# A three-level windowed attention with experts: scores for seven head groups taken from K and Q in place, score tiles over two PSUM banks

## The chip, the cores and the metric

The kernel runs on all 8 cores of one Trainium2 chip, each with one sequence of the batch (1024 tokens of 256 numbers, f32). The cores don't talk to each other. The metric is device time in microseconds (us) of the slowest core. The kernel before takes 368.02 us, the median of 3 runs (367.09 to 368.23).

## What is computed

```
x = x + attn(layernorm(x))         # three levels, window widths 128, 256, 512, each overlapping the last by 64
x = x + experts(layernorm(x))      # 8 experts of 128 hidden units, top 2 by sqrt(softplus(logit)), and a shared one

def _mha(x, Win, bin_, Wout, bout):               # for one window, 8 heads of 32
    q, k, v = split(x @ Win.T + bin_)
    attn = softmax(q @ k.T / sqrt(32))
    return (attn @ v) @ Wout.T + bout

for level in range(3):
    stride = chunk - 64
    outs = [_mha(cur[:, i:i + chunk], *params[level]) for i in range(0, L, stride)]
    cur = concatenate(outs)[:, :L];  chunk *= 2
```

A level's output is cut to the tokens that the next one needs, so level 0 has 7 windows of 128, level 1 has 4 of 256, and level 2 has 2 of 512.

## The kernel before, in words

**Units and heads.** Each level is cut into two *units* of up to 512 queries (4 and 3 windows, 2 and 2, 1 and 1), and each unit into two *head groups* hg of four heads. Numbered 4·level + 2·unit + hg, there are twelve head groups, h0 to h11. Every operation has a tuple: ("ST", 2, 1, 0, ...) belongs to level 2, unit 1, head group 0, that is h10.

**Operations of a head group.** K and Q project the keys and queries of four heads into one PSUM bank: six matmuls in three passes (values are split into a rounded high part and a low rest, fp32r). ScalarE writes the high part and VectorE the low one into `pack`, with head g at partitions 32g to 32g+31 (L700, L807). V projects the values. S (L1061) takes for one head the score rows of up to 512 columns from `pack`, high parts alone, and VectorE takes the row maxima of that bank (L815). MT (L1069) transposes the maxima, VectorE writes their negatives in two parts `nm` (L822, L825). ST (L1083) computes the real scores minus the maximum, keys down and queries across. It contracts 98 rows: three times 32 rows (high·high, high·low, low·high) and two rows of ones against `nm`. So K and Q must first be *stacked* by DMA from `pack` into `stacked` (12 DMAs for both head groups of a unit, L545), and `nm` by 2 more (L552). ScalarE takes exp into `probs` (L719). PS and PV (L1106) sum the probabilities and weight the values, four heads side by side in 32 columns each. INV (L837 to L841) and NORM (L850, L852, and on GpSimd L641) divide. In level 0, S and ST have 128 columns a matmul, in level 1 256, in level 2 512.

**Order.** One list, `plan`, gives the order of all operations, and each engine walks it and takes what is its own; no engine but TensorE's weight loads goes out of order. ST items alternate between two banks, `st` and `st1b`, so one is filled while the other is exponentiated. `ahead` lists K, Q, V, S and MT of the next unit, `spaced` spreads them between the ST items of the unit now running, and PS and PV of a step follow one step behind. SyncE walks the same list: at Q of hg 1 it issues the 12 stacking DMAs of the unit, at MT the 2 of `nm`, at "PX" (level 1) the loads of x and of the second expert weights.

**Experts.** Fills (starred in no list, but separate tuples) are preparation of folded weights (PT, PB, PC) in levels 0 and 1, and from the last unit on the expert work of the first token group: LN (F1, FN), transposes (T2), router (LG, LT), top 2 (TP), log1p series and square root (LP on VectorE, L946 to L963, CW on GpSimd, L664 to L672), CT (transposes of the combine weights, waits for CW), CB, W1, W2. After the last ST some 74 us of expert work remain.

## Time and profile before

| | |
|---|---|
| median of 3 runs | 368.02 us (367.09 to 368.23) |
| the profiled execution | 367.32 us |
| its span (first to last instruction, slowest core) | 365.5 us |
| the other cores' spans | 359.4 to 365.1 us |
| mean granted TensorE clock, all cores | 0.879 to 0.896 |
| PE busy / DVE / ACT / POOL | 89% / 54% / 35% / 15% of the span |
| DMA of `stacked<-pack` | 72 issues of 256 KB, 6.1 us to landing |

### The profile page before, as it was taken

What the parts mean: (1) busy time and instruction counts of PE and PEld (TensorE: products, weight loads), DVE (VectorE), ACT (ScalarE), POOL (GpSimd) and SP (SyncE); (2) the same over time, 40 slices, a digit from 0 to 9 for tenths busy, and PEclk for the clock granted to TensorE, in tenths of its full rate; (3) what the DMA queues carried; (4) which work ended last, traced back from release to release, by engine and by line L of the source; (5) the groups of instructions that cost most, each with busy time, mean ns of one, the idle gap of its engine ahead of it and who ended that gap; (6) DMA issues with size and microseconds to landing.
All of it is one profiled execution on the core that took longest, in us unless ns stands there. A gap on an engine that the chain in (4) does not pass through costs nothing.

```text
span 365.5 us, 5402 instructions; the slowest of 8 cores (359.4 to 365.5 us)
## 1 busy us (share of the span) xinstructions
PE 325.2 (89%) x2018; PEld 212.8 (58%) x2018; DVE 196.4 (54%) x447; ACT 126.4 (35%) x234; POOL 54.0 (15%) x65
## 2 busy tenths in 40 slices
PE   7298998999699975699896999989989999999896
PEld 3198676587597541555544643325355487878685
DVE  1462336566512795075862348773474638939270
ACT  1230343331024620232133444444657406334150
POOL 1810001100000001000101000931230222030400
PEclk9787798996659965578586999999999999999999
DMA  6829788019642947149200194000000000000000
GB/s 153 269 47 216 144 176 173 4 35 213 123 111 44 215 93 212 35 93 208 46 2 4 38 213 96 2 4 0 2 1 2 1 2 30 0 31 2 29 0 29
DMA packets 16268, 28.28 MB, mean 77 GB/s; under 512 B 3005, under 2 KB 10867, under 8 KB 16243
## 3 DMA queue, kind: packets, MB, share of 16 engines
q1 hardware_dynamic: 16243, 27.94, 34.1%
q8 instruction: 16, 0.26, 0.3%
q14 instruction: 9, 0.07, 0.1%
HBM read 7.78 MB, written 1.05 MB: 24 GB/s over the span
## 4 chain that ended last, share of the span: by engine, by line
PE 60%; DVE 13%; issue 12%; DMA 5%; SPq 3%; POOL 3%; ACT 3%; POOLq 0%; DVEq 0%; ACTq 0%
PE f L1010 10%; PE a L1010 9%; PE sum L1106 7%; PE o L1106 7%; PE st L1083 5%; DVE mx L815 5%; PE st1b L1083 5%; PE a L1061 3%; PE f L1061 3%; SPq L545 3%; DMA bouts_sb<-bout 2%; DMA stacked<-pack 2%; PE a L1211 2%; PE f L1147 2%; POOL cw L664 2%
## 5 line engine op out<-in xcount | busy, mean ns | idle before, releaser
L719 ACT ACTIVATE probs<-st 128x512 f32<-128x512 f32 (+2 forms) x55 | 32.2, 585 | 67.6 <-PE st L1083 67.3
L815 DVE TENSOR_REDUCE mx<-f 128x1 f32<-128x512 f32 (+3 forms) x58 | 37.1, 674 | 20.4 <-PE a L1061 10.7
L641 POOL TENSOR_TENSOR xt_lo<-o_n,xt_hi 128x512 fp32r<-128x512 f32 (+2 forms) x12 | 14.2, 1179 | 206.5 <-DVE xt_hi L852 206.5
L719 ACT ACTIVATE probs<-st1b 128x512 f32<-128x512 f32 (+2 forms) x55 | 32.1, 583 | 32.8 <-PE st1b L1083 32.8
L815 DVE TENSOR_REDUCE mx<-a 128x1 f32<-128x512 f32 (+3 forms) x54 | 34.9, 673 | 14.0 <-PE a L1061 11.7
L1083 PE MATMUL st<-stacked 98*128 98x256 f32 (+2 forms) x92 | 30.2, 397 | 11.4 <-issue 10.5
L1083 PEld LDWEIGHTS st<-stacked 98*128 98x128 f32 x92 | 16.4, 208 | 33.8 <-issue 18.1
L1106 PE MATMUL o<-probs,v_sb 128*32 128x512 f32 (+4 forms) x368 | 35.1, 457 | 1.0 <-ACT probs L719 1.0
L1106 PE MATMUL sum<-probs,ones 128*32 128x512 f32 (+4 forms) x368 | 35.5, 461 | 0.5 <-ACT probs L719 0.5
L1083 PE MATMUL st1b<-stacked 98*128 98x256 f32 (+2 forms) x92 | 29.0, 385 | 0.0
L1061 PE MATMUL a<-pack 32*128 32x256 f32 (+2 forms) x84 | 26.0, 415 | 3.1 <-DVE mx L815 2.4
L1061 PE MATMUL f<-pack 32*128 32x128 f32 (+2 forms) x100 | 24.4, 396 | 1.1 <-DVE mx L815 0.9
L1083 PEld LDWEIGHTS st1b<-stacked 98*128 98x128 f32 x92 | 16.3, 211 | 10.9 <-issue 9.5
L972 DVE SCALAR_TENSOR_TENSOR late<-late 128x256 f32<-128x256 f32 x36 | 15.1, 420 | 11.3 <-ACT late L765 11.1
L1061 PEld LDWEIGHTS a<-pack 32*128 32x128 f32 x84 | 12.8, 202 | 13.6 <-DVE mx L815 7.1
L664 POOL TENSOR_TENSOR cw<-sp,half 128x16 f32<-128x16 f32 x4 | 11.6, 2900 | 54.7 <-DVE sp L963 54.7
L1061 PEld LDWEIGHTS f<-pack 32*128 32x128 f32 x100 | 12.5, 200 | 11.2 <-issue 5.0
L807 DVE SCALAR_TENSOR_TENSOR pack<-f,bcol,pack 128x512 fp32r<-128x512 f32 x8 | 6.0, 750 | 19.5 <-ACT pack L700 19.5
L1147 PE MATMUL f<-late 128*128 128x512 f32 (+1 forms) x32 | 14.5, 602 | 1.2 <-DVE pack L807 0.7
L1010 PE MATMUL f<-xt_hi,wl_hi 128*128 128x448 f32 (+3 forms) x24 | 10.9, 454 | 4.5 <-DVE xt_lo L799 4.5
L1106 PEld LDWEIGHTS o<-probs,v_sb 128*32 128x32 f32 x368 | 9.4, 117 | 9.3 <-issue 5.4
L807 DVE SCALAR_TENSOR_TENSOR pack<-a,bcol,pack 128x512 fp32r<-128x512 f32 x8 | 6.0, 751 | 14.4 <-ACT pack L700 14.4
(249 smaller groups left out, 641.5 us busy)
## 6 DMA issues: line engine op xcount, KB each, us to landing
stacked<-pack SPq DMA_DIRECT2D x72, 256.0 KB, 6.1
late<-winT SPq DMA_DIRECT2D x3, 768.0 KB, 7.9
late<-rw SPq DMA_DIRECT2D x2, 512.0 KB, 6.0
late<-x SPq DMA_DIRECT2D x1, 1024.0 KB, 8.1
late<-rw SPq DMA_DIRECT2D x1, 1024.0 KB, 10.5
out<-late SPq DMA_DIRECT2D x4, 256.0 KB, 2.2
late<-woutT SPq DMA_DIRECT2D x3, 256.0 KB, 7.4
probs<-x SPq DMA_DIRECT2D x1, 512.0 KB, 6.2
```

What stands on the lines that cost most here:

```text
L545: sy.dma_start(stacked[32 * r:32 * r + 32, :, u, g, :, :].bitcast(F32), pack[32 * g:32 * g + 32, kp:qp + 1:qp - kp, :, :]).then_inc(stack_ ...
L641: gp.tensor_tensor(xt_lo[:, hg, u * BANK:u * BANK + cu], o_n[:, 0:cu], xt_hi[:, hg, u * BANK:u * BANK + cu].bitcast(F32), ALU.subtract)\
L664: gp.tensor_tensor(cw[:, 0, :, :], sp[:, 5, :, :], half[:, :, :], ALU.pow).then_inc(cw_c, 1)
L719: ac.activation(dst, src, ACT.Exp, scale=SCALE).then_inc(exp_done, 1)
L807: ve.scalar_tensor_tensor(per_window(pack[:, lo, hg, 0:n], l, u).bitcast(F32R), windows(bk[:, :], l, u), bias, per_window(pack[:, hi, hg, ...
L815: ve.tensor_reduce(mx[:, u, m0:m0 + len(tiles)], bk[:, 0:len(tiles) * levels[l].width].rearrange("p (t k) -> p t k", t=len(tiles)), AX_X, ...
L972: ve.scalar_tensor_tensor(tanh, tanh, 1.0, hs[:, e, :], ALU.add, ALU.mult).then_inc(t1_done, 1)
L1010: last = te.matmul(dst, a(k), c(k), start=(n == 0), stop=(n == 3 * KD - 1))
L1061: last = te.matmul(bk[:, t * lev.width:(t + 1) * lev.width], pack[rows, Q_HI, hg, j * P:(j + 1) * P].bitcast(F32R), pack[rows, K_HI, hg, c ...
L1083: last = te.matmul(st_bank[(k - 1) % 2][:, c * lev.width:(c + 1) * lev.width], kst[u][:, g, hg, c0 + kt * P:c0 + (kt + 1) * P], qst[u][:, ...
L1106: last = te.matmul(dst[32 * g:32 * g + 32, col:col + qv], v_sb[:, u, j, 32 * h:32 * h + 32] if kind == "PV" else ones[:, :], pr[:, g, 0:qv ...
L1147: last = te.matmul(bk[:, 0:cn], wout_st[l - 1][:, k, m * P:(m + 1) * P], win_st[l][:, k, c0:c0 + cn], start=(k == 0), stop=(k == KD - 1))
```

## The change

**Two heads at once.** S becomes SP: one item takes the score rows of two heads into two neighbouring banks (up to 128x1024), the matmuls alternating between the heads, and VectorE reduces both in one instruction. The 112 S items become 56 SP items. ST also becomes an item of two heads over two banks (`st`, 128x1024), and ScalarE takes one exp over both. The 110 exps become 56. The two banks are now one buffer: an ST waits for the exp of the ST just before it (it waited for the last but one).

**In place.** For the head groups in TILED (all of level 0, and h4, h6 and h8) nothing is stacked: ST multiplies K and Q where they lie, with 32 rows a head, in three passes and a fourth with one row of ones against the negative maxima, so four matmuls a head where one stood. Their maxima go through a padded tile `mx0`, four transposes, and one copy by ScalarE (`nm0`) instead of two VectorE instructions and two DMAs. Only h5, h7, h9, h10 and h11 are stacked, each head group by 12 DMAs of half the size, at its own Q; two slots take turns, and the DMAs of a group wait (`slot_free`) for the last ST of the group two before it.

**Order.** The spreading by prices is gone. A *cell* is one "burst" of a head group, 512 columns for each of four heads: ST of two heads, then A and a (other work and an SP), the sums PS of the cell before; ST of the other two, B and b, PV of the cell before, C. There are 28 cells: one each for h0 to h3, two each for h4 to h7, four each for h8 to h11. Banks are given out by least recent use.

```diff
+    def cell(k, A=(), a=(), B=(), b=(), C=()):
+        l, u, hg, n = cells[k]
+        before = sums()
+        half = before.index("|") if before else 0
+        plan.extend([("ST", l, u, hg, n, 0)] + list(A) + room(k, ROOMS[0]) + list(a) + before[:half])
+        plan.extend([("ST", l, u, hg, n, 1)] + list(B) + room(k, ROOMS[1]) + list(b) + before[half + 1:] + list(C))
+        ends = n == len(levels[l].bursts(u)) - 1
+        owed.extend([("PS", l, u, hg, n)] + ([("INV", l, u, hg)] if ends else []) + ["|"]
+                    + [("PV", l, u, hg, n)] + ([("NORM", l, u, hg)] if ends else []))
...
+    cell(7, A=V[1, 1][:1], a=S[1, 1, 0][2:3], B=V[1, 1][1:], b=S[1, 1, 0][3:], C=one("MT", 1, 1, 0))
+    cell(8, a=S[1, 1, 1][:1], b=S[1, 1, 1][1:2])
+    cell(9, a=S[1, 1, 1][2:3], B=one("K", 2, 0, 0), b=S[1, 1, 1][3:], C=one("MT", 1, 1, 1) + one("Q", 2, 0, 0))
+    cell(10, A=one("K", 2, 0, 1), a=S[2, 0, 0][:1], b=S[2, 0, 0][1:2], C=S[2, 0, 0][2:3])
+    cell(11, A=one("Q", 2, 0, 1), a=S[2, 0, 0][3:4], B=V[2, 0][:1], b=S[2, 0, 0][4:5], C=S[2, 0, 0][5:6])
...
+    more = {13: (fill(("PWO",)), fill(("PX",))), 15: ([], one("K", 2, 1, 0)), 16: (one("Q", 2, 1, 0), []),
+            17: (one("K", 2, 1, 1), []), 18: (one("Q", 2, 1, 1), V[2, 1][:1]), 19: (V[2, 1][1:], [])}
+    for h in ((2, 0, 0), (2, 0, 1), (2, 1, 0), (2, 1, 1)):
+        k = at[h]
+        then = {(2, 0, 0): (2, 0, 1), (2, 0, 1): (2, 1, 0), (2, 1, 0): (2, 1, 1)}.get(h)
+        pairs = S[then] if then else []
+        for n in range(4):
+            A, B = more.get(k + n, ([], []))
+            if k + n == FIRST_OUT:
+                A, B = [("OP", 0)], [("OP", 2)]
+            cell(k + n, A, pairs[2 * n:2 * n + 1], B, pairs[2 * n + 1:2 * n + 2],
+                 one("MT", *then) if then and n == 3 else ())
+    sums_now()
+    plan.append(("HOOK", None))
+    plan += [("OP", t) for t in range(out_tiles // 2, out_tiles, 2)]
+    plan.append(("HOOK", None))
...
+TILED = (0, 1, 2, 3, 4, 6, 8)
...
+            if op[0] == "SP":
+                b = min((b for b in ring if b % 2 == 0), key=lambda b: (max(used[b], used[b + 1]), b))
+                mine = (b, b + 1)
+            else:
+                b = min(ring, key=lambda b: (used[b], b))
+                mine = (b,)
...
+        def packed(h):
+            return pack01[:, h - 2, :, :] if h in (2, 3) else pack[:, h % 2, :, :]
...
+        def last_st(h):
+            return max(n for o, n in st_no.items() if number(*o[1:4]) == h)
+
+        def slot_free(eng, h):
+
+            i = stacks.index(h)
+            if i:
+                eng.wait_ge(st_ready, last_st(stacks[i - 2] if i > 1 else 3))
+
...
+                if kind == "Q" and number(*op[1:]) in stacks:
+                    h = number(*op[1:])
                     sy.wait_ge(a_dve, a_dve_no[op])
+                    slot_free(sy, h)
                     for r, (kp, qp) in enumerate(STACKED):
                         for g in range(4):
-                            sy.dma_start(stacked[32 * r:32 * r + 32, :, u, g, :, :].bitcast(F32),
-                                         pack[32 * g:32 * g + 32, kp:qp + 1:qp - kp, :, :]).then_inc(stack_in[u], 16)
...
+                if kind == "MT" and number(*op[1:]) in stacks:
+                    h = number(*op[1:])
                     sy.wait_ge(a_dve, a_dve_no[op])
                     for r in range(2):
-                        sy.dma_start(qst[u][96 + r:97 + r, :, :, :].bitcast(F32),
-                                     nm[:, u, r, :]).then_inc(rows_in[u], 16)
...
+                    if h - 2 in stacks:
+                        act.wait_ge(stack_in[slot(h - 2)], STACK * (earlier(h - 2) + 1))
+                    elif h > 5:
+                        act.wait_ge(st_ready, last_st(h - 2))
...
+                    act.wait_ge(st_ready, st_no[op])
+                    if pair == 0:
+
+                        wait(act, pv_done, k - 2)
+                    ac.activation(both(probs[:, (k - 1) % 2, pair * 2 * BANK:(pair + 1) * 2 * BANK]), both(st[:, :]),
+                                  ACT.Exp, scale=SCALE).then_inc(exp_done, 1)
...
+                    ve.tensor_reduce(cols,
+                                     bk.rearrange("p (g t k) -> p g t k", g=2, k=lev.width)[:, :, 0:n, :],
...
+                if kind == "SP":
+                    _, l, u, hg, c, p = op
+                    lev, pk = levels[l], packed(number(l, u, hg))
                     pe.wait_ge(hi_done, hi_no[("Q", l, u, hg)])
-                    for t, j in enumerate(score_tiles(l, u, c)):
+                    for t, j in enumerate(lev.chunks(u)[c]):
                         c0 = j * P // lev.width * lev.width
-                        last = te.matmul(bk[:, t * lev.width:(t + 1) * lev.width],
-                                         pack[rows, Q_HI, hg, j * P:(j + 1) * P].bitcast(F32R),
-                                         pack[rows, K_HI, hg, c0:c0 + lev.width].bitcast(F32R), start=True, stop=True)
+                        for i in range(2):
+                            rows = slice(32 * (2 * p + i), 32 * (2 * p + i) + 32)
+                            last = te.matmul(bk[:, i * BANK + t * lev.width:i * BANK + (t + 1) * lev.width],
+                                             pk[rows, Q_HI, j * P:(j + 1) * P], pk[rows, K_HI, c0:c0 + lev.width],
+                                             start=True, stop=True)
...
+                    wait(pe, exp_done, k - 1)
+                    for s, (w, kt) in enumerate(lev.bursts(u)[b]):
+                        c0, qv = w * lev.width, lev.queries(lev.units[u][w])
+                        keys, at_q = slice(c0 + kt * P, c0 + (kt + 1) * P), slice(c0, c0 + qv)
+                        if h in stacks:
+
+                            for i in range(2):
+                                c = i * BANK + s * lev.width
+                                last = te.matmul(st[:, c:c + qv], stacked[0:98, slot(h), 0, 2 * p + i, keys],
+                                                 stacked[0:98, slot(h), 1, 2 * p + i, at_q], start=True, stop=True)
+                            continue
+
+                        for n, (kp, qp) in enumerate(STACKED):
+                            for i in range(2):
+                                g, c = 2 * p + i, i * BANK + s * lev.width
+                                rows = slice(32 * g, 32 * g + 32)
+                                te.matmul(st[:, c:c + qv], packed(h)[rows, kp, keys], packed(h)[rows, qp, at_q],
+                                          start=(n == 0), stop=False)
+                        for i in range(2):
+                            g, c = 2 * p + i, i * BANK + s * lev.width
+                            last = te.matmul(st[:, c:c + qv], ones_r[32 * g:32 * g + 1, :],
+                                             nm0[32 * g:32 * g + 1, h % 4, at_q], start=False, stop=True)
```

SyncE, its queue of DMAs from the loads of x and weights (at PX) to the outputs. `stacked<-pack` are the stacking DMAs, `stacked<-nm` those of the maxima. Before:

```order
L579 DMA b_st<-late 18x256
L580 DMA b_st<-late 9x256
L586 DMA late<-x 128x8x256
L587 DMA late<-rw 128x8x256
L588 DMA late<-sw 128x256
L552 DMA stacked<-nm 1x32x128 x2
L545 DMA stacked<-pack 32x2x1024 x12
L552 DMA stacked<-nm 1x32x128 x2
L545 DMA stacked<-pack 32x2x1024 x12
L552 DMA stacked<-nm 1x32x128 x2
L592 DMA out<-late 128x2x256 x4
```

and now:

```order
L603 DMA b_st<-late 18x256
L604 DMA b_st<-late 9x256
L610 DMA late<-x 128x8x256
L611 DMA late<-rw 128x8x256
L612 DMA late<-sw 128x256
L576 DMA stacked<-nm 1x16x128 x2
L569 DMA stacked<-pack 32x2x512 x24
L576 DMA stacked<-nm 1x16x128 x4
L616 DMA out<-late 128x2x256 x4
```

Where batches of stacking and maxima took turns, two batches (h10, then h11) now stand ahead of the maxima of h10, and the second batch waits for the last ST of h9.

TensorE, where one head group's (before: one unit's) last ST gives way to the next's first in level 2. The transpose of the maxima is `<-ident,mx`. Before:

```order
L1083 MATMUL st<-stacked 128x512
L1069 MATMUL f<-ident,mx 32x128
L1083 MATMUL st1b<-stacked 128x512
L1106 MATMUL o<-probs,v_sb 32x512 x4
L1106 MATMUL sum<-probs,ones 32x512 x4
L1106 MATMUL o<-probs,v_sb 32x512 x4
L1083 MATMUL st<-stacked 128x512
```

and now (from h10 to h11):

```order
L1121 MATMUL gen<-ident,mx 16x128
L1154 MATMUL st<-stacked 128x512 x2
L1186 MATMUL sum<-probs,ones 32x512 x4
L1154 MATMUL st<-stacked 128x512 x2
L1186 MATMUL o<-probs,v_sb 32x512 x4
```

The ST and three groups of sums that stood between the transpose and the next unit's first ST now stand behind that ST, which directly follows the transpose.

VectorE, in the first cell of h11. The `sp` rows are the log1p series (LP), the STREAM_TRANSPOSE to STREAM_TRANSPOSE rows are INV, the last row takes what CT transposed. Before:

```order
L954 TENSOR_SCALAR sp<-sp 128x16
L958 SCALAR_TENSOR_TENSOR sp<-sp 128x16 x6
L961 SCALAR_TENSOR_TENSOR sp<-sp 128x16
L963 SCALAR_TENSOR_TENSOR sp<-lgp,sp 128x16
L837 STREAM_TRANSPOSE o_n<-sum 128x512
L839 RECIPROCAL rcol<-o_n 128x16
L841 STREAM_TRANSPOSE rinv<-rcol 128x512
L850 TENSOR_TENSOR o_n<-o,rinv 128x512
L852 CAST xt_hi<-o_n 128x512
L966 CAST ct<-f 27x256
```

and now:

```order
L880 STREAM_TRANSPOSE o_n<-sum 128x512
L882 RECIPROCAL rcol<-o_n 128x16
L884 STREAM_TRANSPOSE rinv<-rcol 128x512
L989 TENSOR_SCALAR sp<-sp 128x16
L991 RECIPROCAL sp<-sp 128x16
L993 SCALAR_TENSOR_TENSOR sp<-sp 128x16
L995 SCALAR_TENSOR_TENSOR sp<-sp 128x16
L997 TENSOR_SCALAR sp<-sp 128x16
L1001 SCALAR_TENSOR_TENSOR sp<-sp 128x16 x6
L1004 SCALAR_TENSOR_TENSOR sp<-sp 128x16
L1006 SCALAR_TENSOR_TENSOR sp<-lgp,sp 128x16
L893 TENSOR_TENSOR o_n<-o,rinv 128x512
```

INV stood behind the series and now stands ahead of it.

## Rows read from the trace of the kernel before

**Rows 1.** Stretches: us, busy time of each engine, PEclk the granted clock.

```profile
17.40:103.70 86.30, 78.94 (x605) 63.45 (x606) 42.80 (x81) 22.43 (x40) 6.90 (x11) 0.82 0.62 129
103.70:195.60 91.90, 78.17 (x489) 46.30 (x489) 51.81 (x89) 28.14 (x48) 4.67 (x4) 0.74 0.44 98
195.60:291.90 96.30, 91.98 (x520) 43.34 (x519) 53.66 (x134) 49.19 (x92) 22.11 (x16) 0.97 0.17 34
291.90:365.50 73.60, 67.88 (x390) 56.11 (x389) 41.97 (x129) 22.89 (x50) 12.42 (x20) 1.00 0.04 15
...
196.00:200.00 4.00, 3.74 (x10) 2.85 (x10) 0.00 (x0) 1.79 (x4) 0.00 (x0) 0.50 0.00 0
```

**Rows 2.** TensorE's waits in 103.7 to 195.6: us in total, times, longest.

```profile
PE st L1083 <- issue: 9.8, 2, 7.0
PE a L1061 <- DVE mx L815: 2.4, 1, 2.4
```

**Rows 3.** Timeline of TensorE: start, us, line, operands, count.

```profile
22.70 0.67 PE L1061 MATMUL f<-pack 32*128 32x128 f32 x8
...
52.44 0.66 PE L1083 MATMUL st<-stacked 98*128 98x128 f32 x4
...
217.51 1.07 PE L1106 MATMUL sum<-probs,ones 128*32 128x512 f32 x8
218.51 0.50 PE L1083 MATMUL st<-stacked 98*128 98x512 f32 x1
218.94 0.50 PE L1061 MATMUL f<-pack 32*128 32x512 f32 x2
...
261.44 0.50 PE L1083 MATMUL st<-stacked 98*128 98x512 f32 x1
261.77 0.40 PE L1083 MATMUL st1b<-stacked 98*128 98x512 f32 x1
```

**Rows 4.** The chain of waits: a wait, and one projection of six 512-column matmuls.

```profile
142.32 7.02 issue
...
204.19 1.40 PE a L1010 x6
```

**Rows 5.** Timeline of ScalarE: one instruction of 1536 columns and one of 512.

```profile
12.93 1.48 ACT L682 ACTIVATE wl_hi<-late 128x1536 fp32r<-128x1536 f32 x1 [10.92 <-DMA bouts_sb<-bout]
...
245.18 0.60 ACT L719 ACTIVATE probs<-st 128x512 f32<-128x512 f32 x1 [3.22 <-PE st L1083]
```

**Rows 6.** VectorE's reductions, two in a row.

```profile
216.51 1.28 DVE L815 TENSOR_REDUCE mx<-f 128x1 f32<-128x512 f32 x2
```

**Rows 7.** The stacking DMAs: ns min/median/max of an issue; one batch.

```profile
L545 SPq DMA_DIRECT2D stacked<-pack x72: 585/1020/1557, 24.3 to 218.3; - x72
...
207.13 12.38 SPq L545 DMA_DIRECT2D stacked<-pack  x12
```

**Rows 8.** From the transpose of the maxima to the next unit's first ST, level 2.

```profile
240.82 0.27 PE L1069 MATMUL f<-ident,mx 128*32 128x128 f32 x1
...
241.75 1.18 SPq L552 DMA_DIRECT2D stacked<-nm  x2
...
244.68 0.47 PE L1083 MATMUL st<-stacked 98*128 98x512 f32 x1 [0.64 <-issue]
```

**Rows 9.** The `nm` DMAs' time to landing.

```profile
DMA to landing us min/median/max: 2.2/2.2/7.5
```

**Rows 10.** LP, CW, CT and INV on the way to the combine weights.

```profile
259.87 0.18 DVE L946 TENSOR_SCALAR sp<-sp 128x16 f32<-128x16 f32 x1
...
262.72 2.90 POOL L664 TENSOR_TENSOR cw<-sp,half 128x16 f32<-128x16 f32 x1 [9.19 <-DVE sp L963]
...
264.89 0.72 DVE L837 STREAM_TRANSPOSE o_n<-sum 128x512 uint32<-128x512 uint32 x1 [2.25 <-PE sum L1106]
...
266.68 0.69 DVE L850 TENSOR_TENSOR o_n<-o,rinv 128x512 f32<-128x512 f32 x1
...
266.77 0.38 PE L1188 MATMUL f<-ident,cst 128*27 128x128 f32 x2 [0.29 <-POOL cst L672]
```

More of the change, by code:

```diff
@@ L102, in ahead @@
-def ahead(levels, l, u):
-    lev = levels[l]
-    tiles = len(lev.steps(u))
-    values = [("V", l, u, v) for v in range(0, tiles, 2)]
-    out = [(kind, l, u, hg) for hg in range(2) for kind in "KQ"]
-    if u:
-        out, values = out + values, []
-    for hg in range(2):
-        chunks = -(-lev.unit_cols(u) // P // lev.heads_per_item)
-        scores = [("S", l, u, hg, c, g) for c in range(chunks) for g in range(4)]
-        half = len(scores) // 2
-        out += scores[:half] + values[hg:hg + 1] + scores[half:]
-    return out + [("MT", l, u)]
@@ L794, in attn_op @@
                     dve.wait_ge(hi_done, hi_no[op])
-                if kind in ("S", "MT", "OP"):
+                if kind in ("SP", "OP") or kind == "MT" and not by_act(op):
                     bk = bank_of(op)
@@ new lines, in attn_op @@
+                    pe.wait_ge(a_dve, max(a_dve_no[o] for o in a_items if o[:4] == ("SP", l, u, hg)))
+                    h = number(l, u, hg)
+                    if h in TILED:
+                        for t in range(4):
+                            last = te.transpose(bk[:, t * P:(t + 1) * P], mx0[:, h % 4, t:t + P], ident[:, :])
+                    else:
+                        last = te.transpose(bk[0:16, 0:P], mx[:, slot(h), :], ident[:, :])
+                    last.then_inc(a_ready, 1)
```

406 lines of the change are left out of this document (198 added, 208 removed).

## The prediction

> **What bounds the kernel now.** I read the stretches first. They are cut at the first ST of each level and at the end of attention [rows 1]. PE is busy in 79 to 96% of each, so the other engines matter only where PE waits for them. The granted clock tells more: 0.82 in level 0, 0.74 in level 1, 0.97 in level 2, 1.00 in the expert tail. As a mix of the two levels 1.2 and 2.4 GHz, level 1 spends 52% of its 91.9 us, 48 us, at the lower one; 13.7 us of the stretch PE is idle, so some 34 us of work ran at half speed, which cost about 17. Level 0 has 31 us at the lower level, level 2 some 6.
>
> Then PE's waits in level 1 [rows 2]: 9.8 of the 13.7 idle us are two waits of ST for the negative maxima. The longer, 7.02 us [rows 4], has its two DMAs queued behind the loads of x and of expert weights.
>
> Then the timeline, for what a piece of PE work costs at the full clock. A projection streams six 512-column matmuls in 1.40 us, 0.233 each [rows 4]. But one 512-column ST between sums and an S takes 0.43 (218.51 to 218.94), and the sums of four heads 1.00 (217.51 to 218.51) [rows 3]. 512 columns at 2.4 GHz are 0.21, so each change of kind costs some 0.22 beside the streaming. Two ST in a row cost 0.33 each [rows 3]. In level 2 a step with scores is 4 ST, 4 slots of S and two sums: 8 x 0.43 + 2.00 = 5.44 us; one without S is 4 x 0.33 + 2.00 = 3.33. PE is the bound there.
>
> **Two heads at once.** The trace has the case: `x2` at 218.94 is two heads with 512 columns each in one 0.50, and eight 128-column matmuls of two heads take 0.67 [rows 3], so a pair of 128 columns costs (0.67 - 0.22)/4 = 0.11. At 256 columns I take 0.118, half of a 512-column projection matmul. Two heads cost one.
>
> **Level 0.** Before: 14 ST groups of 0.59 (0.66 less overlap [rows 3]) = 8.3 us. Now four groups of 16 pairs (16 x 0.11 + 0.22 = 2.0) and four of 12 (1.6): 14.4, so +6. SP against S gives back some 2, fewer groups of sums 1, and two PCs move to level 1 (two times 768 columns at the sums' 0.78 for 512: 2.3). The work stays about equal. The stacks go, but their landing (some 18 us: 12.4 for the issues [rows 7], 6.1 to landing) was covered by preparation. What is gained are holes: 7.4 us idle, a clock of 0.82; 128-column pairs are paced by their issue and lose little at 1.2 GHz. I take -6 of a possible 0 to -12.
>
> **Level 1.** ST: 32 x 0.43 = 13.8 before; now eight in-place groups (8 x 0.118 + 0.22 = 1.16) and eight stacked (4 x 0.118 + 0.22 = 0.69): 14.8. Sums: 32 x 0.61 = 19.5 against 16 x 1.00, as two steps share one change of kind: -3.5. S and SP: some 30 slots of 0.43 against 20: -4. PCs +2.3. Work about -4. Waits: instead of 9.8 us two waits for DMAed maxima, covered in part by a Q of 1.2 to 1.4 (2.7 each, from 3.8 below), and two for the ScalarE copy (1.3 each): 8.0. The wait behind a long VectorE instruction (2.4 [rows 2]) and its like: -2. Of the 17 us lost to the clock I expect half back, as fewer waits precede: -8. Sum -15, bounds -5 and -24.
>
> **Level 2.** All from rows at the full clock.
> - Work. A stacked cell with SP: 2 x (0.21 + 0.43) for ST, 2 x 0.43 for SP, 2.00 for sums = 4.16, eight of them; an in-place cell (h8) has ST of 4 x 0.21 + 0.22 = 1.07 and takes 5.0, four; h11 has no SP, 3.33, four. 66.7 us against 8 x 5.44 + 8 x 3.33 = 70.1: -3.4.
> - One buffer for ST. The exp of 1024 columns: from 0.60 for 512 and 1.48 for 1536 [rows 5], 1.04, plus 0.14 of hand-over. Behind an ST stand SP and a sum, 1.43, which hide it; in h11 a bare sum of 1.00 leaves 0.2 a half cell, where no expert work stands: +0.6.
> - Waits for the maxima. From the transpose to the next ST are 3.86 us [rows 8]: transpose, two VectorE instructions, two issues, landing. Before, an ST and three groups of sums stood in between and 0.64 was left. Now ST follows directly: 3.5 idle after the transpose and 0.3 ahead of it, where the reduction over two banks (1.28 for two in a row [rows 6]) outlasts PV. At h9 and h11: 2 x 3.8 - 0.6 = +7.0.
> - **The queue of SyncE at h10.** The second batch of 12 stacking DMAs (h11) waits for the last ST of h9, and the maxima of h10 are queued behind it, whose ST follows PV and the transpose. A batch takes 12.38 us to issue, 585 ns at the least for one DMA [rows 7]: 7.0 to 12.4. Halved transfers should issue nearer the low end, as the medians look like a full queue (256 KB a us): 8.5. From first `nm` issue to ST 2.93 [rows 8]; behind PE's last ST stand SP, PV and transpose, 1.7. Stall 8.5 + 2.9 - 1.7 = +9.7, bounds 8.2 (7.0) and 18.9 (12.4, and a landing of 7.5 instead of 2.2 [rows 9]). Queued behind that ST on PE are all of h10 and the experts.
> - **The series behind INV.** LP took 259.87 to 262.72, CW and the casts until CT at 266.77, so 6.9 us [rows 10]. Now INV (1.8, 264.89 to 266.68) comes first and waits for PS of h10's last cell. From that PS: 1.8 + 6.9 = 8.7. PE has until CT only an ST, PV and another ST, with two waits for exp: 2.7. Stall 6.0, less 0.3 before: +5.5, bounds 3 and 7.
> - Clock. After the old wait of 2.79 us at 192.1 the granted clock was 0.50 in 196 to 200 [rows 1]. That restart (2.5 us) falls away, as h8's maxima come by ScalarE. But the waits at h9, h10, h11 and CT, each longer, should bring three or four: +7.5 - 2.5 = +5, bounds 0 and 10.
> - The split of the expert weights (VectorE, 2.6 us), now between h8's first SPs: +1.
>
> Sum of level 2: -3.4 + 0.6 + 7.0 + 9.7 + 5.5 + 5 + 1 = +25.4. The tail keeps its operations: 0.
>
> **Sum.** -6 - 15 + 25.4 = +4.4 on a span of 365.5: 369.9; with the 1.8 around it 371.7. The profiled execution is 0.7 under the median, so 372.4.
>
> **Rivals.**
> - *The clock stays up.* If with fewer waits it keeps near 1.00 until h9, level 0 gives 12 and level 1 24, and the restarts of level 2 fall away too (-2.5 instead of +5): -36 + 17.9 = -18, 350. For it: in the old level 2 it stayed 1.00 in the same kind of work. Against it: both levels still hold PB, whose one-column matmuls stream next to nothing, and level 1 four waits for maxima. It decides once levels 0 and 1 together give over 25 us.
> - *The queue is worse.* A batch as slow as now and a landing behind it: +9, 381. For it: same number of rows a DMA (64). Against it: half the bytes.
> - *VectorE becomes the bound.* Reductions over two banks take 2 x 0.69 and SPs wait for banks: some 52 x 0.14 = +7, 380. Against it: VectorE has some 2.3 us a half cell in level 1, PE 2.9. The Trainium skill, "TensorEngine Tiling (Array Packing)", Performance Considerations, says that packing speeds TensorE up but not the emptying of PSUM, which can become the bound; by that rule this rival would be the likeliest. The trace has VectorE at 52 of 92 us in level 1, so it is not yet.
> - *Pairs don't run at once* (the change doesn't do what it says). Some 300 pair slots would cost double, +41: 413. Against it: the `x2` row.
>
> **Chances.** Forecast (slower) 0.44, worse queue 0.10, VectorE 0.05, pairs 0.02; clock stays up 0.33; the gains of levels 0 and 1 just cancel level 2, within 0.3% (about what a measurement of this kernel can tell from no change), 0.06. The forecast's own range is 367 to 379. Slower 0.60, same 0.06, faster 0.34. The range for 8 in 10 reaches into the clock case and takes in the worse queue: 351 to 385.
>
> **What would show it.** Right: ST of h10's first cell waits 8 to 13 us with SyncE issuing 12 `stacked<-pack` ahead of `stacked<-nm`; ST of h9 and h11 wait 3.5 to 4; CT waits 5 to 6 for GpSimd's `cst`; VectorE's `mx` rows number 56, with some 1.25 us each; level 2 lasts some 120 us. Wrong: level 1 under 70 us at a clock over 0.9, or a batch that issues in the shadow of PE work.

## The result, and the profile after

| | before | after |
|---|---|---|
| time, median | 368.1 us (4 runs, 367.1 to 370.1) | 412.8 us (4 runs, 411.0 to 421.3) |
| ratio | 1 | 1.118, 95% interval 1.109 to 1.126 |
| spans of the eight cores, profiled execution | 359.4 to 365.5 us | 396.1 to 419.6 us |
| level 0, median of the eight cores | 86.4 | 77.6 |
| level 1 | 86.6 | 82.0 |
| level 2 | 92.0 | 144.9 |
| tail | 78.7 | 79.8 |
| levels 0 and 1, fastest and slowest core | 168.6, 177.5 | 154.0, 177.8 |

44.7 us slower, where 4.4 had been forecast. In this table and below, level 0 runs from 17.4 us to the first ST of level 1, level 1 to the first ST of h8, level 2 to the start of the last ST, and the tail to the end, each read on every core and then the median taken. An execution on eight cores is now and then disturbed (some cores longer, at a lower clock), as the profiled one of the changed kernel was (421.3 us), so ratios leave such executions out while medians are over all. I read the changed kernel on core 7, whose span of 396.1 us and clock of 0.845 match the quickest cores of its other executions (395.9 us, 0.845).

TensorE's stretches at those cuts, of the kernel before on core 5 (us, busy us and instructions, granted clock, DMA share, GB/s):

```profile
17.40:102.30 84.90, 77.68 (x603) 0.82 0.63 134
102.30:190.10 87.80, 74.78 (x488) 0.77 0.45 101
190.10:281.90 91.80, 87.51 (x488) 0.96 0.17 36
281.90:360.60 78.70, 72.97 (x425) 1.00 0.04 14
```

And of the changed kernel on core 7, the same columns:

```profile
17.40:93.20 75.80, 73.07 (x759) 0.86 0.16 39
93.20:171.40 78.20, 66.81 (x599) 0.89 0.20 44
171.40:316.30 144.90, 116.83 (x554) 0.72 0.15 38
316.30:396.10 79.80, 73.03 (x425) 1.00 0.04 14
```

Levels 0 and 1 gained on this core what was hoped, and level 2 lost 53 us. Its idle time went from 4.3 to 28.1 us, so +24. A mean clock of 0.72 is a mix of 1.2 and 2.4 GHz with 56% of the stretch, 81 us, at the lower; before it was 7. Had TensorE been busy in all of these, the clock would have cost (81 - 7)/2 = 37. Laid over its busy time, 66.4 us of work fell into the lower clock, before it 6.5, so it cost (66.4 - 6.5)/2 = 30. Idle and clock are the loss.

TensorE's waits on core 7 (us in total, times, longest):

```profile
PE st L1154 <- DMA stacked<-nm: 14.5, 3, 8.2
PE gen L1270 <- POOL cst L702: 6.8, 2, 5.5
PE gen L1121 <- DVE mx L858: 4.8, 5, 1.4
...
PE st L1154 <- issue: 4.3, 2, 2.5
PE st L1162 <- ACT probs L756: 2.4, 3, 1.5
```

The first is h9, h10 and h11 waiting for their rows of maxima: 3.18, 8.22 and 3.11 us. SyncE's own line shows the queue. The 24 stacking issues stand in one row, and the rows of h10 behind them. In [rows 8] the rows of maxima left 0.9 us behind the transpose, here 6.0 behind one at 240.21:

```profile
207.20 1.19 SPq L576 DMA_DIRECT2D stacked<-nm  x2
215.01 31.11 SPq L569 DMA_DIRECT2D stacked<-pack  x24
246.17 1.20 SPq L576 DMA_DIRECT2D stacked<-nm  x2
```

The granted clock through h8 and into h9 (windows of 5 us, core 7, TensorE alone):

```profile
170.00:175.00 5.00, 2.82 (x20) 0.84 0.00 0
175.00:180.00 5.00, 4.31 (x22) 0.50 0.00 0
180.00:185.00 5.00, 5.00 (x26) 0.50 0.32 89
...
200.00:205.00 5.00, 5.00 (x18) 0.50 0.00 0
...
215.00:220.00 5.00, 5.00 (x22) 0.50 0.71 153
220.00:225.00 5.00, 5.00 (x22) 0.74 0.74 161
225.00:230.00 5.00, 5.00 (x30) 1.00 0.01 3
```

This is what the forecast did not have. The clock falls in h8's first two half cells (at 174.9) and stays at 0.50 until h8's last cell (205.6), though TensorE is busy 5.00 of 5.00 us. TensorE's timeline says what it did there (start, us, line, operands, count, idle before):

```profile
171.44 0.96 PE L1162 MATMUL st<-pack 32*128 32x512 f32 x6 [0.73 <-issue]
...
174.32 1.23 PE L1162 MATMUL st<-pack 32*128 32x512 f32 x6 [1.45 <-ACT probs L756]
...
177.09 1.65 PE L1162 MATMUL st<-pack 32*128 32x512 f32 x6 [0.69 <-ACT probs L756]
...
181.38 1.65 PE L1162 MATMUL st<-pack 32*128 32x512 f32 x6
...
185.68 1.64 PE L1162 MATMUL st<-pack 32*128 32x512 f32 x6
```

Two short waits (0.73 and 1.45 us) come before the clock falls and one of 0.69 behind it, then none, and from 177.09 on every group takes 1.65 us where it took 0.96. Four us ahead of h8's first ST, TensorE had also waited 1.60 us for maxima. A half cell is 4.3 us (181.38 to 185.68). h8 lasts 38.3 us on this core, 38.7 in the median. In h9 to h11 the clock is at 0.50 for another 50 us (median of the cores).

### The profile page after: what moved, and what is told of

Read it like the earlier page. It is cut to its first block, busy times and chain, and to the rows that moved or that the text cites. A ratio compares the mean times of both kernels' runs of the same rounds, so it can differ in the third digit from the quotient of the medians.

```text
span 419.6 us, 5851 instructions; the slowest of 8 cores (396.1 to 419.6 us)
## 1 busy us (share of the span) xinstructions
PE 361.0 (86%) x2357; PEld 238.5 (57%) x2357; DVE 192.2 (46%) x389; ACT 124.1 (30%) x187; POOL 51.2 (12%) x67
## 4 chain that ended last, share of the span: by engine, by line
PE 62%; issue 16%; DVE 9%; POOL 3%; DMA 3%; ACT 3%; SPq 3%; POOLq 0%; DVEq 0%
PE gen L1054 15%; PE st L1162 8%; PE sum L1186 7%; PE gen L1229 5%; PE o L1186 5%; PE gen L1107 4%; PE st L1154 4%; DVE mx L858 4%; PE st L1293 3%; PE st L1166 2%; DMA bouts_sb<-bout 2%; POOL cw L694 2%; PE gen L1223 2%; SPq L569 2%; PE st L1054 1%
## 5 line engine op out<-in xcount | busy, mean ns | idle before, releaser
L756 ACT ACTIVATE probs<-st 128x1024 f32<-128x1024 f32 (+2 forms) x56 | 55.2, 986 | 143.9 <-PE st L1154 78.9
L858 DVE TENSOR_REDUCE mx<-gen 128x2 f32<-128x1024 f32 (+3 forms) x55 | 65.6, 1200 | 42.1 <-PE gen L1107 41.0
L1154 PE MATMUL st<-stacked 98*128 98x512 f32 (+2 forms) x80 | 27.7, 449 | 18.7 <-DMA stacked<-nm 14.4
L1162 PE MATMUL st<-pack 32*128 32x128 f32 (+3 forms) x240 | 36.7, 431 | 3.8 <-ACT probs L756 2.4
L1154 PEld LDWEIGHTS st<-stacked 98*128 98x128 f32 x80 | 13.4, 219 | 45.6 <-issue 39.6
L1162 PEld LDWEIGHTS st<-pack 32*128 32x128 f32 x240 | 26.5, 279 | 18.4 <-issue 13.8
L1107 PE MATMUL gen<-pack 32*128 32x256 f32 (+2 forms) x152 | 29.9, 460 | 3.3 <-DVE mx L858 2.1
L1054 PE MATMUL gen<-xt_hi,wl_hi 128*128 128x448 f32 (+3 forms) x44 | 20.4, 463 | 7.2 <-DVE xt_lo L837 5.0
L1293 PE MATMUL st<-late 128*128 128x256 f32 x108 | 25.4, 385 | 1.1 <-ACT probs L756 1.1
L1229 PE MATMUL gen<-late 128*128 128x512 f32 (+1 forms) x32 | 20.8, 807 | 0.0
L1166 PE MATMUL st<-nm,ones_r 1*128 1x128 f32 (+4 forms) x104 | 20.1, 382 | 0.0
```

The lines of the kernel that those rows point to most:

```text
L756: ac.activation(both(probs[:, (k - 1) % 2, pair * 2 * BANK:(pair + 1) * 2 * BANK]), both(st[:, :]), ACT.Exp, scale=SCALE).then_inc(exp_don ...
L858: ve.tensor_reduce(cols, bk.rearrange("p (g t k) -> p g t k", g=2, k=lev.width)[:, :, 0:n, :], AX_X, ALU.max).then_inc(a_dve, 1)
L1054: last = te.matmul(dst, a(k), c(k), start=(n == 0), stop=(n == 3 * KD - 1))
L1107: last = te.matmul(bk[:, i * BANK + t * lev.width:i * BANK + (t + 1) * lev.width], pk[rows, Q_HI, j * P:(j + 1) * P], pk[rows, K_HI, c0:c0 ...
L1154: last = te.matmul(st[:, c:c + qv], stacked[0:98, slot(h), 0, 2 * p + i, keys], stacked[0:98, slot(h), 1, 2 * p + i, at_q], start=True, st ...
L1162: te.matmul(st[:, c:c + qv], packed(h)[rows, kp, keys], packed(h)[rows, qp, at_q], start=(n == 0), stop=False)
```

## The experiments

Theory A, on seeing this: groups of in-place matmuls hold the granted clock down. Theory B: late work and waits bring it down, whatever form the matmuls have. Level 2's length is the number to compare. It varies less between the cores of one kernel (144.0 to 148.2 in the changed one), while levels 0 and 1, which no edit but the one at h8's start touches, vary from core to core by some 20 us and move the time of a kernel by more than some edits do. Each level was read in one profiled execution of each kernel.

**q_late.** In SyncE's stream (the order in words, not code):

```diff
-  h11: 12 stack DMAs, then h10: 2 DMAs of maxima
+  h10: 2 DMAs of maxima, then h11: 12 stack DMAs
```

> SyncE issues the twelve stacking transfers of h11 behind the rows of maxima of h10, not ahead of them; nothing else is changed. Theory A (each wait of TensorE for rows costs its own length and a stretch at the lower clock behind it): the wait of 8.2 us ahead of h10 falls to about 3.1, as at h9 and h11, which still drops the clock, so 5 us less: about 407.5. Theory B (the wait is not SyncE's queue but the transfers' landing): the wait stays 8 and the time 412. The clock in h8 stays at 0.50 under both.

Measured: 414.5 us (6 runs, 402.8 to 416.6); the time tells nothing. Level 2 does: 140.8 for 144.9, and TensorE's waits (core 1):

```profile
PE st L1161 <- DMA stacked<-nm: 9.5, 3, 3.2
```

Three waits of at most 3.2 each: the wait at h10 was SyncE's queue, and theory A's 5 us of wait came; the median core of all runs went from 404.2 to 398.0.

**h8_form.**

```diff
-                        if h in stacks:
+                        if h in stacks or h == 8:
+                            sl = 1 if h == 8 else slot(h)
```

> The scores of h8 with the matmuls of a stacked group (one of 98 rows a head) that read what h7 left in the second buffer; no transfer is added, the maxima of h8 still come by ScalarE and are not used, so what is left out is the right scores of h8 (and its exponentials are scaled to stay finite). Theory A (groups of h8 in place are what keeps the granted clock at 0.50): the clock of h8 is back at 1.00 after one or two half cells, the half cells fall from 4.3 us to 2.2 to 2.5, and the time falls by some 14 us, to about 399. Theory B (late work ahead of h8 and its own waits hold the clock, whatever form the matmuls have): the clock stays 0.50 over h8, a half cell is 3.75 us as in h9 at that clock, and the time falls by 4.4, to about 408.

Measured: 410.4 us, ratio 1.113 (1.105 to 1.121). Level 2 is 138.0 for 144.9, h8 33.6 for 38.7. On core 1:

```profile
175.00:180.00 5.00, 2.44 (x12) 1.00 0.00 0
180.00:185.00 5.00, 4.34 (x12) 0.50 0.00 0
...
195.00:200.00 5.00, 5.00 (x19) 0.50 0.18 64
200.00:205.00 5.00, 5.00 (x22) 0.61 0.00 0
```

The clock falls all the same, so the form isn't what brings it down. It is back after 24 us on six cores, after 31 on one and after 10 on one, and on two of the eight with 10 us or more of h8 left. Theory A had "back after one or two half cells"; B had it low over all of h8, and the size (5.1 for its 4.4). Neither stands as written.

**mt_early.** In level 2 (all in the plan of the cells; in words, not code):

```diff
-  pairs 2, 2, 2, 2 a cell; MT at the end of the fourth
+  pairs 3, 3, 2, 0 a cell; MT in the fourth, behind its first ST
```

> In level 2 the pairs of the next head group go into the first three cells of a group (3, 3 and 2), and its maxima are transposed in the fourth cell behind the first group of scores, so that a group of scores and two half sums stand between them and the next group's first scores. Theory A: the waits of 3.2 and 3.1 us at h9 and h11 go, that of h10 falls from 8.2 to about 5, and the stretches at 1.2 GHz behind h9 and h11 (three and two half cells, 1.5 us each) go too: 9.5 + 7.5 = 17 us less, about 396. Theory B (the clock in level 2 is low for another reason and the waits only show it): 9.5 less, about 403.

Measured: 407.7 us (5 runs); level 2 134.1, so 10.8 less of the 17. The waits for rows fell from 14.5 to 9.3, all of it at h10:

```profile
PE st L1156 <- DMA stacked<-nm: 9.3, 1, 9.3
```

I had expected 5 there: an earlier transpose doesn't help a transfer whose place is behind a batch that waits for h9's last ST. The clock did as A had it in kind: at 0.50 for 37.5 us in h9 to h11 instead of 50. In h8, which the edit leaves alone, it stayed down as before.

**waits_gone.** Both edits, and the router's series LP, CW one place ahead of INV:

```diff
+    placed[6], placed[7] = placed[6] + placed[7], []
```

> Three edits at once: SyncE issues the transfers of h11 behind the rows of h10, the maxima are transposed in the fourth cell as in the run before, and the router's logarithm series stands ahead of the inverse of h10's sums on VectorE. Theory A: the waits of 14.5 us for rows and 5.5 for the router's transposed weights go, and the cold stretches behind them, some 10 us: about 383, with h8 still at 0.50 over its four cells. Theory B (waits alone, no clock back): 20 less, about 393.

Measured: 394.4 us (394.0 to 395.0), ratio 1.070 (1.065 to 1.075): B's figure. But level 2 is 120.1 for 144.9, so -24.8, between A's 30 and B's 20, and in h9 to h11 the clock was at 0.50 for 17 us instead of 50, which B excludes. The time fell by less, 18.4: the slowest core has 174.6 us in levels 0 and 1, against 159.4 in the median. h9 now takes 25.9 to 26.1 us for 36.8 to 40.0. h8 is still 33.8, at 0.50.

**h8_stacked.** h8 leaves TILED; its maxima are transposed ahead of level 1's last sums, and the transfers of h9 go behind h8's maxima. So the form is not the only thing that changed at h8's start.

```diff
-TILED = (0, 1, 2, 3, 4, 6, 8)
+TILED = (0, 1, 2, 3, 4, 6)
```

> The kernel of the run waits_gone with h8 stacked by DMA too (only level 0, h4 and h6 in place), h8's maxima transposed ahead of the last sums of level 1, and the transfers of h9 issued behind the rows of h8. Theory A (in-place groups hold the clock at 1.2 GHz): h8 begins at full clock and stays there, its four cells fall from 33.8 us to about 25 (a stacked half cell at full clock 2.1, the side work as it is), and the time falls by 8 to 9, to about 386. Theory B (the drop at h8's start comes from the work around it, the split of the expert weights above all): the clock is low in h8 again, the cells take 31 to 32, and the time is 392. Theory C (a batch of transfers more beside level 1 and h8 costs what the form saves): 394 or above.

Measured: 381.6 us (4 runs, 372.6 to 384.3). Level 2 110.7, -9.4, all of it in h8: 24.4 for 33.8, as theory A had it (25). C falls. But the clock was at 0.50 over 7 to 21 us from some 3.5 us into h8, so the number was right and its reason ("stays there") was not.

**h11_in_place.**

```diff
-                        if h in stacks:
+                        if h in stacks and h != 11:
```

> The reverse: the kernel of the run waits_gone with the scores of h11 by in-place matmuls on its own K and Q, though its transfers are still made and waited for; the maxima used are those left by h3 (its exponentials are scaled to stay finite), so the right scores of h11 are left out. Theory A: the granted clock falls to 0.50 in h11 as it does in h8, and stays there until the tail's matmuls of full height; a group of scores takes 1.65 + 0.62 us for 0.73, the eight half cells of h11 some 10 us longer (29 to 39): about 404. Theory B (the clock falls by waits only, and h11 has none of its own now): a group takes 0.85 + 0.3 at full clock, the time rises by 8 x 0.4 = 3, to 397.5.

Measured: 389.1 us, ratio 1.054 (1.048 to 1.060); h11 30.8 for 29.2, level 2 121.8 for 120.1, +1.7 where B had 3. Theory A falls here. TensorE, core 5:

```profile
267.01 0.96 PE L1173 MATMUL st<-pack 32*128 32x512 f32 x6
267.80 0.40 PE L1177 MATMUL st<-nm,ones_r 1*128 1x512 f32 x2
268.12 1.06 PE L1197 MATMUL sum<-probs,ones 128*32 128x512 f32 x8
269.31 0.96 PE L1173 MATMUL st<-pack 32*128 32x512 f32 x6
```

In-place groups run at full clock, and cost 0.2 us a group more than stacked ones. The total is below that of waits_gone although level 2 is longer; in the profiled execution levels 0 and 1 took 165.9 us at most, for 174.6. So I formed theory D: a few short waits bring the clock down; in-place scores can keep full clock, but beside pairs of maxima they don't bring it back.

**h8_stacked_op.** Output projections and CT half a cell later.

```diff
-                A, B = [("OP", 0)], [("OP", 2)]
+                A, B = [], [("OP", 0), ("OP", 2)]
+    placed[8], placed[9] = [], placed[8] + placed[9]
```

> The kernel of the run h8_stacked with two more edits: the output projections 0 and 2 stand half a cell later (the first waited 3.9 us for the low part that GpSimd writes behind h9's last sums), and the router's transposed weights half a cell later (they waited 2.8). Theory A: 3.9 + 2.8 = 6.7 less and 2 to 3 of clock: about 9 below the run h8_stacked, about 377. Theory B (the waits move to what is behind them, the experts of the first tokens): no change from h8_stacked.

Measured: 370.8 us (4 runs, 366.9 to 376.5); level 2 102.4, -8.3 where theory A had 9. The waits for `cst` (2.8) and for h9's result (3.9) are gone. The second had not been GpSimd's queue. In h8_stacked GpSimd was idle 11.58 us before it wrote h9's low part (core 0):

```profile
236.47 1.26 POOL L679 TENSOR_TENSOR xt_lo<-o_n,xt_hi 128x512 fp32r<-128x512 f32 x1 [11.58 <-DVE xt_hi L907]
```

TensorE had stopped at 233.92. In between VectorE finished two reductions of maxima (until 235.33) and then took 1.14 us for the result and its high part, so the projection stood too close behind the sums.

**split_late.** The changed kernel again, with PW1 cut in four:

```diff
-                 + fill(("PR",)) + one("MT", 2, 0, 0) + fill(("PW1",))
+            pa = {13: fill(("PW1", 1)), 14: fill(("PW1", 2))}.get(k + n, [])
+            pb = {12: fill(("PW1", 0)), 14: fill(("PW1", 3))}.get(k + n, [])
```

> The changed kernel with one edit: the split of the expert weights (one copy of 2.1 us on ScalarE and one subtraction of 2.6 us on VectorE, both ahead of h8's first scores) is cut in four and laid into the first three cells of h8, each behind a pair's maxima. h8 stays in place. Theory D (the stop of TensorE of 1.5 to 2.2 us, on maxima that wait behind the split, drops the clock; in-place matmuls hold a clock that is up but do not bring a dropped one up): the first half cells of h8 run without a wait over 1 us, the clock stays at 1.00, a group of scores takes 0.96 + 0.3 us and h8's cells 24 to 26 us instead of 38.5: about 14 less, 399. Theory A (in-place groups of 512 columns beside pairs cannot hold the clock): it falls within some us all the same, the cells take 37 to 38.5 and the time is 411 to 412.

Measured: 418.6 us (4 runs, 403.5 to 419.6); level 2 144.2, h8 37.8. Theory D in this form falls: the split isn't the cause alone. The waits left at the start of h8 were 0.73, 0.89 and 0.69 us (core 7), the wait of 1.6 us ahead of h8 was as before, and the clock fell in all cores.

**waits_gone_split.** The same edit on waits_gone.

> The kernel of the run waits_gone (394.4) with the same edit; h8 is in place. Theory D: h8's 33.8 us become 22 to 24, level 2 some 110 us, the time 384. Theory A: no change, 394.

Measured: 387.5 us, ratio 1.040 (1.033 to 1.046). Most of this is again levels 0 and 1 (slowest core 164.6 us for 174.6): level 2 went from 120.1 to 117.5 only, and h8 is 33.7 at 0.50, where D had 22 to 24. As theory A had it for h8. On four of the cores the clock had already fallen some 2.7 us ahead of h8's first ST, behind the wait of 1.6 us.

**all_stacked_split.** The same edit on h8_stacked_op.

> The kernel of the run h8_stacked_op (370.8) with the same edit. Theory D: the 15 to 20 us at 1.2 GHz at h8's start go, h8's 30 to 32 us become 23 to 24: 7 to 8 less, about 363, which would be faster than the kernel before by 1 per cent. Theory A says nothing of h8 stacked; if the drop comes from what stands ahead of h8 (waits of 0.6 to 0.9 us in level 1's last cell) and not from the split, no change: 371.

Measured: 365.5 us (6 runs, 360.1 to 375.7) against 368.1 for the kernel before, measured beside it; the ratio 0.983 (0.977 to 0.988) rests on two executions, too few to call it a gain. Level 2 101.0 for 102.4. h8 is 24.3 to 25.6 on six cores, with the clock at 0.50 for 17 us, and 19.1 and 19.3 on two, with 3.4 us: those 5 us and more are what the drop costs in h8. Theory D's 7 to 8 us did not come.

**h8_start_covered.** waits_gone_split, with work where TensorE waited at h8's start:

```diff
-    sums_now()
-    plan += S[2, 0, 0][6:7] + V[2, 0][1:] + S[2, 0, 0][7:] + fill(("PR",)) + one("MT", 2, 0, 0)
+    plan += S[2, 0, 0][6:] + V[2, 0][1:] + one("MT", 2, 0, 0)
+    sums_now()
+    more = {12: (fill(("PR",)), []), ...
```

> The kernel of the run waits_gone_split (387.5) with h8's maxima transposed ahead of the last sums of level 1 and the projection of the last bias (1.1 us of TensorE) laid behind h8's first scores, where TensorE waited 0.9 us for the exponential. h8 is in place. Theory D (short waits drop the clock, in-place matmuls only fail to bring it back): at least some cores pass the start at full clock and then hold it: h8 22 to 25 us on them for 33, the time near 380. Theory A (h8's own stretch of in-place scores beside pairs cannot hold full clock): 0.50 from the third half cell on in all cores, the time 387.

Measured: 385.1 us, ratio 1.032 (1.026 to 1.038). One kernel shows both. h8 took 22.1, 23.1 and 22.1 us on cores 1, 4 and 7, and 31.0 to 32.1 on the other five. Core 1:

```profile
180.00:185.00 5.00, 4.60 (x30) 1.00 0.04 9
185.00:190.00 5.00, 4.65 (x28) 0.66 0.02 6
190.00:195.00 5.00, 5.00 (x42) 1.00 0.57 169
195.00:200.00 5.00, 5.00 (x36) 1.00 0.83 282
```

Core 3 of the same execution, doing the same:

```profile
175.00:180.00 5.00, 4.61 (x40) 1.00 0.00 0
180.00:185.00 5.00, 5.00 (x28) 0.54 0.01 4
185.00:190.00 5.00, 5.00 (x24) 0.50 0.49 159
...
200.00:205.00 5.00, 5.00 (x18) 0.50 0.02 3
```

Its only wait in h8 was one of 0.32 us for maxima, 4 us in; cores 2 and 6 did the same. Waits of 0.93 and 0.58 us stood 3 to 8 us ahead of h8 on all cores. On cores 0 and 5 the clock held for 10 us in place and fell behind a wait of 1.42 us for maxima. So h8 in place can hold full clock (theory A is wrong), and on these five cores the lost clock came back only in h8's last cell or behind it (D). But cores 1, 4 and 7 dipped too, 5 us into h8, and came back after 3.4 us with the same work, which D does not explain.

**all_covered.** PR behind h8's first scores, on all_stacked_split.

> The kernel of the run all_stacked_split (365.5) with that projection behind h8's first scores. Theory D: the 15 us at 1.2 GHz that six of eight cores had in h8 shrink or go, h8 26 us for 29 on them: 362 to 363. If the drop comes from the waits of 0.4 to 1.6 us for maxima in level 1's last cell instead, no change: 365.

Measured: 372.1 us (14 runs, 365.3 to 378.9), ratio 0.994 (0.989 to 0.999). h8 is 23.7 to 23.8 on every core, with 10 us at 0.50, and level 2 100.4 for 101.0: 0.6 for the 3 expected. The time is above that of all_stacked_split by its slowest cores (levels 0 and 1 take 173.1 against 163.2 us on the slowest of the profiled executions); the median core of all runs is the same, 357.1 and 356.9, where the kernel before has 363.5 to 363.9.

**h11_wait_in_place.** h11_in_place with MT at the end of h10's last cell.

> The kernel of the run h11_in_place (389.1) with h11's maxima transposed at the end of h10's last cell, as the changed kernel does it, so that h11 in place begins behind an uncovered wait of about 3 us. Theory D: the clock falls at the wait and stays at 0.50 through most of h11 in place; a group of scores takes 1.65 + 0.62 us for 0.97 + 0.3; the eight half cells take 38 to 42 us for 31, the time is 398 to 400. Rival (the experts' matmuls of full height between the groups bring it back as fast as beside stacked groups, in 10 us): only the wait and some 3 us behind it, about 395.

Measured: 404.0 us (5 runs, 390.4 to 411.3), but the median core is 385.9 for 380.3. h11 32.7 us for 30.8, level 2 126.0 for 121.8, tail 81.9 for 80.3. On core 1:

```profile
270.00:275.00 5.00, 4.63 (x20) 0.50 0.01 3
...
280.00:285.00 5.00, 4.45 (x22) 0.50 0.00 0
285.00:290.00 5.00, 5.00 (x42) 0.94 0.00 0
```

Theory D's 38 to 42 us did not come, the rival's course did: the clock fell at the wait and came back 17 us later, on every core, though the scores were in place. What differs from h8 is what stands between the scores: experts' matmuls of 128 rows here, pairs of 32 rows there. In windows of 1 us, the return in h8 in place also came, on every core of waits_gone_split, some 5 us behind the start of the next projection of 128 rows, which stands in h8's last cell. That is theory E, with the elapsed time as its rival, and I moved such matmuls.

**values_in_h8.** On waits_gone_split:

```diff
-            17: ..., 18: (one("Q", 2, 1, 1), V[2, 1][:1]), 19: (V[2, 1][1:], [])}
+    more = {13: (fill(("PWO",)), fill(("PX",)) + V[2, 1]), ...
+            17: ..., 18: (one("Q", 2, 1, 1), [])}
```

> The kernel of the run waits_gone_split (387.5, level 2 117.5, h8 at 0.50 from its third half cell to its last) with both value projections of unit 1 (24 matmuls of 128 rows and 256 columns, in h9 before) moved into h8's second cell. Finer windows show that the clock of h8 in place comes back with the projection of 128-row matmuls in its last cell, on all cores. Theory E (matmuls of 128 rows bring the clock back, in-place scores with pairs and sums do not): the clock is at 1.00 from the projections on, within h8; level 2 falls by 5 to 8, to 110 to 112, if it then holds. Rival F (the clock returns after its own time, 30 us in this work): no return before h8's end, level 2 as it was or 2 more, 117.5 to 119.

Measured: 380.3 us (4 runs, 374.0 to 385.4); level 2 110.8 for 117.5, h8 29.5 for 33.8 though it holds 24 matmuls more. On core 3, whose projections end at 193.3:

```profile
180.00:185.00 5.00, 4.31 (x28) 0.50 0.00 0
...
192.00:193.00 1.00, 1.00 (x7) 0.50 1.02 336
193.00:194.00 1.00, 0.77 (x4) 0.91 1.07 375
194.00:195.00 1.00, 0.93 (x10) 1.00 1.08 378
195.00:200.00 5.00, 5.00 (x44) 1.00 0.23 81
```

The same core number of waits_gone_split, with no projection until 205.3:

```profile
190.00:195.00 5.00, 5.00 (x24) 0.50 0.98 335
...
205.00:210.00 5.00, 5.00 (x16) 0.50 0.00 0
210.00:215.00 5.00, 4.13 (x23) 0.93 0.00 0
```

On seven cores the clock came back within a microsecond of the projections' end, on the eighth 1 to 2 us before it, 10 to 21 us after the drop for 31 to 38, and the in-place scores behind them (0.96 us a group) kept it. Theory E has the number and the place, and rival F falls, as the return moved with the projections. E's other half, that in-place scores never bring the clock back, is not shown: cores 1, 4 and 7 of h8_start_covered came back without a projection.

**values_split.** V[2, 1][:1] in h8's second cell, V[2, 1][1:] in its third.

> As values_in_h8, but one value projection in h8's second cell and the other in its third. Theory E: 12 matmuls at a time bring it back later or on fewer cores, if it wants a run of them; level 2 111 to 117. Rival F: 117.5 to 119.

Measured in one execution (387.9 us): level 2 114.5, between. The clock came back behind the second projection on six cores, behind the first on two.

**all_stacked_values.** The same move on all_stacked_split.

> The kernel of the run all_stacked_split (365.5, level 2 101.0, the clock at 0.50 for 17 us in h8 on six cores) with the same move. Theory E: 17 us become 8 to 10, level 2 falls by 3 to 4, to 97 to 98, time 362. Rival F: no change in either.

Measured: level 2 97.8 for 101.0, 7 us at 0.50 in h8 for 17: theory E. The time, 371.3 us (6 runs, 367.2 to 373.7), is above all_stacked_split's 365.5 all the same; the median core of all runs is 355.5 for 356.9. Levels 0 and 1 took 170.7 on the slowest core of the profiled execution, for 163.2.

## Why the prediction was wrong

Level 2, by its steps:

- **Queue of SyncE at h10, +9.7: right.** The wait is 8.22 us, a batch issued in 7.6 us (q_late; forecast 8.5), and from the first issue of the maxima to the ST it took 2.5 (forecast 2.9). q_late took 5.0 of the wait away by order alone; the rest is the uncovered transpose.
- **Waits for maxima, +7.0: right.** 3.18 and 3.11, with 0.39 and 1.25 ahead of them; mt_early took them away.
- **LP behind INV, +5.5: right.** 5.5 for `cst`. In waits_gone 2.8 were left.
- **One ST buffer, +0.6; the split, +1:** too small in h8's first half cells, where no sum is owed. TensorE waited 1.45 and 0.69 us for the exponential, and laying the split elsewhere took 0.56 of that away (split_late).
- **Work, -3.4.** An exponential takes 1.02 us (1.04 forecast), a reduction over two banks 1.22 (1.25). h8 in place, with only 3.4 us at the lower clock, is 22.1 us (h8_start_covered), forecast 20.0; stacked it is 19.1 (all_stacked_split), by the forecast's cells 16.6. Both hold a projection of 1.6 us that those cells leave out. With the lower clock taken out, TensorE's work in level 2 is 83.6 us for 84.3 on the two cores, -0.6 and not -3.4.
- **Clock, +5, bounds 0 to 10: the step that failed.** It cost some 30. I counted restarts by long waits and gave each the 2.5 us of [rows 1], 5 us of work at half speed. But the stretches at 0.50 were 30 us long in h8 and 50 in sum in h9 to h11. In h8 the work that stood there did not bring the clock back on most cores, where 24 matmuls of 128 rows did (values_in_h8). And h8, priced at full clock, was to begin without a drop, though it was the first group with one ST buffer, no sums owed and PW1 beside it. Undoing h8's form, together with the move of its maxima, gave 9.4 (h8_stacked), 128-row matmuls in it 6.7, and taking the waits away (and the clock lost behind them) 24.8 (waits_gone). What first brings the clock down at h8's start stays open: waits of 1.60, 0.73 and 1.45 us stand before it, and no run takes away the first alone.

So level 2 was +52.9 instead of +25.4: idle +24 (forecast 7.0 + 9.7 + 5.5 + 0.6 = 22.8), the rest nearly all the clock (some 30).

**Level 0, -6: right** (-8.8). One argument in it was wrong: "128-column pairs are paced by their issue and lose little at 1.2 GHz". The six matmuls of a window took 0.50 us at full clock and 0.84 at the lower one.

**Level 1, -15: too much** (-4.6 in the median, -9.6 between the two cores shown, from 87.8 to 78.2). Its terms add up to -15.8. On those two cores, idle time fell by 1.6 where I had 3.8, work by 0.3 where I had 4, and the clock gave 7.6 us where I had 8 (31.3 us of work at the lower clock before, 16.0 now). Other cores took 82 to 90 us.

**The slowest core.** I summed on one core. The metric takes the slowest of eight, and the change spread them: levels 0 and 1 together run from 154 to 178 us in one execution, so the slowest core has nothing of the gain (177.8 against 177.5) and the whole of the loss.

**Rivals.** The clock did not stay up: levels 0 and 1 together gave 13.4 us in the median, 18.7 on core 7, where 25 would have decided for it. Pairs do run at once: three pairs of 512 columns take 0.96 us; that this rival's 413 is next to the measured 412.8 is chance. The queue was no worse than forecast (7.6 us a batch). VectorE did not become the bound: TensorE's waits for maxima come to 8.9 us on core 7, 2.0 of them in level 2, on a reduction of 1.22 us. The Trainium skill, "TensorEngine Tiling (Array Packing)", Performance Considerations, warns that emptying PSUM may become the limit of packed matmuls; by the waits, the trace does not agree for this kernel, though at h8's start the emptying (exponential and maxima) was what TensorE waited for.

The Trainium skill, "TensorE: Matmul & The Clock Gate", Part 1, describes the slow clock as the resting state that sustained activity releases. The trace agrees if this is not read as the profile's busy time: the rows of h8 show TensorE busy in all of 25 us and still at 0.50, and in values_in_h8 the clock returned with 128-row matmuls.

## What to carry to other kernels

A new wait costs its own length and a stretch at half clock behind it. Here the second was the larger (30 us against 24), and longest in h8, where 32-row scores and pairs stood behind it. Price such a stretch at both clocks; a run of 128-row matmuls laid early into it gave 6.7 us here. On one queue, order transfers by when they are needed, not by when their data is ready: a batch that waits for a buffer holds back all behind it. And read all cores: a change can widen their spread without moving their median.
